# The product of step size and input on GpSimd instead of VectorE, in a chunked selective scan

## What was changed

In VectorE's program the product of `dd[:, 0]` (the step size) and `xin` (the input) leaves slot 3; GpSimd does it ahead of its multiplication of slot 5, after waiting for the step size and for the input of that chunk. VectorE's first subtraction, in slot 4, waits for the product by semaphore. GpSimd's program now also runs, for that product alone, in the periods in which it has no chunk to multiply.

```diff
@@ -242,10 +242,17 @@
                 nc.gpsimd.memset(cz[k][:], 0.0).then_inc(S["s_psz"], 1)
 
             def period(p, k, ls, p0):
-                l = ls[1]
-                if l is None:
-                    return
+                l, c, kx = ls[1], p + 2, (p0 + 2) % 3
                 for s in range(SLOTS):
+                    if s == 5 and ls[3] is not None:
+                        pool.wait_ge(S["s_dl"], c + 1)
+                        if ls[3] == 0:
+                            pool.wait_ge(s_xt[kx], thirds(c, p0 + 2) * 16)
+                        else:
+                            pool.wait_ge(S["s_xin"], c - (FIRST[1] - 1))
+                        nc.gpsimd.tensor_tensor(dd[:, 1, :], dd[:, 0, :], xin[kx][:], ALU.mult).then_inc(S["s_dd"], 1)
+                    if l is None:
+                        continue
                     t, es = s // 2, slice(32 * (s % 2), 32 * (s % 2) + 32)
                     now = hb[k][:, t, :, es]
                     if t == 0:
@@ -311,10 +318,9 @@
                         dve.wait_ge(S["s_rz"], c + 1)
                         wait(dve, S["s_p2"], c, c0)
                         nc.vector.tensor_tensor(dd[:, 0, :], zt[:], rz[:], ALU.add).then_inc(S["s_dl"], 1)
-                        dve.wait_ge(S["s_dl"], c + 1)
-                        nc.vector.tensor_tensor(dd[:, 1, :], dd[:, 0, :], xin[kx][:], ALU.mult).then_inc(S["s_dd"], 1)
                     if s == 4:
                         dve.wait_ge(S["s_p0"], c + 1)
+                        dve.wait_ge(S["s_dd"], c + 1)
                         nc.vector.tensor_tensor(dd[:], dd[:], d3[:, 0], ALU.subtract).then_inc(S["s_r1"], 1)
                     if s == 5:
                         dve.wait_ge(S["s_p1"], c + 1)
```

## The computation

```python
def _ssm_layer(x, A_log, Dp, W_dbc, W_dt, b_dt):
    A = -jnp.exp(A_log)
    dbc = jnp.einsum('ble,ce->blc', x, W_dbc)
    delta, Bm, Cm = jnp.split(dbc, [DT_RANK, DT_RANK + N_STATE], axis=-1)
    delta = jax.nn.softplus(jnp.einsum('blr,er->ble', delta, W_dt) + b_dt)
    dA = jnp.exp(delta[..., None] * A)
    dBx = (delta * x)[..., None] * Bm[:, :, None, :]
    ...  # h[t] = dA[t] * h[t-1] + dBx[t]
    y = jnp.einsum('blen,bln->ble', hs, Cm)
    return y + Dp * x
```

## Where the time went without the edit

| | before |
|---|---|
| median of 3 runs | 8820.09 us (8819.26 to 8822.33) |
| the profiled execution, its own time | 8822.68 us |
| its span in the profile | 8820.9 us |
| VectorE busy | 7978.6 us (90%) |
| TensorE busy | 7529.7 us (85%) |
| ScalarE busy | 7433.9 us (84%) |
| GpSimd busy | 6288.8 us (71%) |
| line 315, VectorE, 263 products | 613.5 us, 2333 ns each |
| line 260, GpSimd, 2624 multiplications | 6246.5 us, 2385 ns each |

### Profiler output for the unedited kernel

The page is one execution under the profiler, slowest core; times in us unless marked ns, Lnnn a source line. Parts: engine busy times, 40 slices in busy tenths (PEclk is TensorE's granted clock), DMA queues, the critical chain, the costliest instruction groups (busy, mean ns, idle before and its releaser), DMA issues. The chain is left out here.

```text
span 8820.9 us, 153763 instructions
## 1 busy us (share of the span) xinstructions
PE 7529.7 (85%) x35582; PEld 2412.9 (27%) x35582; DVE 7978.6 (90%) x7889; ACT 7433.9 (84%) x22265; POOL 6288.8 (71%) x2673
## 2 busy tenths in 40 slices
PE   7888888888888888888888888888888888859979
PEld 2222222222222222222222222222222222216645
DVE  7999999999999999999999999999999999963358
ACT  8999999999999999999988888888888888833322
POOL 6888888888888888888777777777777777730000
PEclk9999999999999999999999999999999999995569
DMA  0000000000000000000000000000000000010000
GB/s 17 14 15 15 14 15 15 14 15 15 14 15 15 14 15 15 14 15 15 21 24 25 24 26 24 24 25 26 24 24 26 25 24 24 24 35 0 0 0 15
DMA packets 341609, 159.55 MB, mean 18 GB/s; under 512 B 123746, under 2 KB 340997, under 8 KB 341126
## 3 DMA queue, kind: packets, MB, share of 16 engines
q1 hardware_dynamic: 341126, 155.26, 6.8%
HBM read 56.53 MB, written 33.95 MB: 10 GB/s over the span
## 5 line engine op out<-in xcount | busy, mean ns | idle before, releaser
L260 POOL TENSOR_TENSOR h<-h 128x1024 f32<-128x1024 f32 x2624 | 6246.5, 2385 | 1494.3 <-DVE h L293 1322.2
L382 ACT ACTIVATE h<-psD,at 128x160 f32<-128x160 f32 x16832 | 6210.5, 549 | 227.9 <-PE psD L472 141.7
L288 DVE TENSOR_TENSOR psX<-psX,bt 128x1024 f32<-128x1024 f32 x2630 | 3222.9, 1225 | 188.7 <-PE psX L411 177.4
L293 DVE TENSOR_TENSOR h<-h,psX 128x1024 f32<-128x1024 f32 x2630 | 3210.3, 1221 | 90.9 <-POOL h L257 0.4
L472 PE MATMUL psD<-row,sel 6*128 6x320 bf16 x8416 | 3018.3, 455 | 77.8 <-ACT h L382 45.2
L485 PE MATMUL psC<-h,cz 128*32 128x320 f32 x16832 | 2725.5, 741 | 8.1 <-DVE h L293 4.2
L411 PE MATMUL psX<-row,sel 6*128 6x512 bf16 x5260 | 1595.0, 603 | 865.2 <-DVE h L293 846.5
L472 PEld LDWEIGHTS psD<-row,sel 6*128 6x128 bf16 x8416 | 866.0, 107 | 2094.6 <-ACT h L382 1761.6
L393 ACT ACTIVATE ysb<-psC 128x320 f32<-128x320 f32 x2104 | 1098.6, 522 | 43.6 <-PE psC L485 29.1
L411 PEld LDWEIGHTS psX<-row,sel 6*128 6x128 bf16 x5260 | 270.9, 99 | 2523.0 <-DVE h L293 1604.3
L485 PEld LDWEIGHTS psC<-h,cz 128*32 128x32 f32 x16832 | 423.8, 140 | 830.0 <-ACT ysb L393 470.8
(11 more groups left out here) (116 smaller groups left out, 4094.7 us busy)
## 6 DMA issues: line engine op xcount, KB each, us to landing
row<-d SPq DMA_DIRECT2D x1578, 40.0 KB
y<-ysb SPq DMA_DIRECT2D x2630, 8.0 KB
yld<-y SPq DMA_DIRECT2D x112, 160.0 KB, 2.4
xin<-xT_in SPq DMA_DIRECT2D x150, 80.0 KB, 1.8
xprev<-xT_in SPq DMA_DIRECT2D x75, 160.0 KB, 2.5
x<-xin SPq DMA_DIRECT2D x113, 80.0 KB, 2.2
xprev<-x SPq DMA_DIRECT2D x37, 160.0 KB, 2.6
out<-ob SPq DMA_DIRECT2D x12, 256.0 KB, 2.3
```

The costliest lines, as they stand in the source:

```text
L260: nc.gpsimd.tensor_tensor(now, now, before, ALU.mult).then_inc(S["s_u"], 1)
L288: nc.vector.tensor_tensor(psX[:, s % 2], psX[:, s % 2], b_t, ALU.mult).then_inc(S["s_m"], 1)
L293: nc.vector.tensor_tensor(now, now, psX[:, s % 2].rearrange("p e n -> p n e"), ALU.add).then_inc(S["s_h"], 1)
L382: nc.scalar.activation(hb[ke][:, :, :, e], psD[ring(ke, i)][:, (e % 2) * COLS:(e % 2 + 1) * COLS].rearrange("p (t n) -> p t n", t=T), ACT. ...
```

## Timing with the edit

Faster: a run takes 1.1% less time than it did.

The changed kernel takes 8720.33 us (8718.85 to 8725.27), against 8819.67 us (8818.85 to 8822.33) before: a ratio of 0.9888, with a 95% interval of 0.9871 to 0.9905. It is faster, by 99 us, where 240 us were forecast; the time lies inside the range.

The account below looks back on a forecast made before the run. VectorE was taken to set the pace where the change acts, with ScalarE capping the gain. Gains of 150 us in the first layer and 90 us later sum to 240 us, giving 8580 us, between 8400 and 8830.

Parts of the forecast that it names:

- The product was slow because of GpSimd: VectorE's product of step size and input: takes 2.34 us, not 0.32, waiting for a GpSimd multiplication begun 0.19 us earlier.
- GpSimd's price, 0.5 us a chunk, and its room: The product on GpSimd: estimated 0.5 us, at most 0.92, fitting in the 2.66 us GpSimd stood idle.
- The first subtraction would wait 0.5 to 0.9 us behind GpSimd's multiplication of slot 5, which ends later now: VectorE's first subtraction: GpSimd's fifth multiplication ends some 0.8 us later, leaving VectorE a net gain of 1.4 to 1.8 us a chunk.
- 150 us in the first layer: First layer: gain capped by ScalarE, which leaves 1.7 us a chunk; 1.0 us taken over 150 chunks.
- 90 us in the two later layers: Later layers, ScalarE 89% busy: gain of 0.8 us a chunk over 113 chunks, as part of the chunks miss the gap.
- The way to the slower side: First subtraction: a late ScalarE copy makes it wait 2.35 us; 263 such chunks give 8925 us; chance of slower 0.18.

## Looking back

### Why the prediction was right in direction and wrong in size

The kernel became 99 us faster because a stall of VectorE went away and came back in another place. The stall that went: the product took 2.35 us a chunk, since it started behind a GpSimd multiplication and waited for its end. The stall that came: VectorE's second subtraction of a chunk, which needs the second of ScalarE's two copies, now starts 0.09 us behind GpSimd's eighth multiplication and takes 2.59 us instead of 0.48, in 111 of the 113 chunks of the later two layers and in 47 of the 150 of the first. With that subtraction one slot later the changed kernel took 8266.8 us instead of 8720.3; with GpSimd held back until it is done, 8380.3 us. Moving it in the kernel before brought nothing (8829.1 us).

- **The product was slow because of GpSimd: right.** With the product left on VectorE and GpSimd's sixth multiplication held until it was done, the product took 0.325 us and the kernel 8697.4 us. So the gain of the change can be had by order alone, with the product on VectorE. Both kernels have the stall of the second subtraction; whether the product's engine matters once that is gone was not tried.
- **GpSimd's price, 0.5 us a chunk, and its room: right.** It measured 0.527 us.
- **The first subtraction would wait 0.5 to 0.9 us behind GpSimd's multiplication of slot 5, which ends later now: about right.** In the later layers it takes 0.646 us instead of 0.483, and waits 0.28 us for ScalarE's copy (25.9 us over 93), 0.44 us together; in the first layer it is 0.863 us and 0.10, so 0.48. In the later layers more than half of it is the wait for the copy, and not for GpSimd.
- **150 us in the first layer: the size was right (158 us), by luck.** The prediction found that ScalarE's busy time leaves 1.7 us a chunk and took 1.0 of them, without saying why 1.0. ScalarE wasn't what held the gain there: with the second subtraction in slot 6 the first layer ended another 105 us earlier. That is 263 us earlier than in the kernel before, 1.75 us a chunk, with ScalarE 97% busy. What held it was the second subtraction: its mean there rose from 0.483 to 1.196 us, and 0.71 us over 150 chunks is 107 us.
- **90 us in the two later layers: wrong, and the step that failed.** They lost 55.2 us. The prediction knew that a subtraction could land behind GpSimd's next multiplication and wait 2.35 us, but it considered the first one only, took it as a matter of part of the chunks, and put the second at nothing. The first is safe, since GpSimd's added product makes its sixth multiplication still run when the first subtraction comes, which then slips in behind it. The second isn't. Counted over the later chunks (4600 to 7100 us) from the start of VectorE's addition ahead to the start of its multiplication behind, the stretch with the product shrank from 3.76 to 1.37 us, the one with the first subtraction grew from 1.54 to 2.07, and the one with the second from 1.54 to 3.91. So 2.39 us came back, and 0.53 and 2.37 were lost: 0.51 us a chunk, where the layers lost 0.49 (55.2 over 112). Without the second subtraction's stall (GpSimd held back until it is done) the same layers took 178.1 us less than in the kernel before (3234.9 instead of 3413.0): without that stall the gain there was about twice the 90 us.
- **Why the second copy is late now.** ScalarE's two copies lie 3.11 us apart before and after, with exponentials between them. While VectorE stood still at the product, ScalarE got ahead, and its second copy was there 1.4 us before it was needed. Without that stall VectorE follows the first copy at once and reaches the second subtraction about 0.18 us too early. GpSimd, released by the same addition, uses that gap. This order is read from the timelines; the same came about with the product on VectorE and its stall removed, but no run moved a copy.
- **The way to the slower side** that the prediction named, a subtraction behind GpSimd's next multiplication in each chunk, was the right mechanism at the neighbouring instruction; it came in nearly all later chunks and about a third of the first layer's.

### What to carry to other kernels

When an instruction of VectorE takes far longer than its shape does elsewhere in the same trace (here 2.34 us against 0.32), look for the GpSimd instruction whose end it follows; before moving it to another engine, try to order the two by a semaphore. When such a stall is removed, go through all the later instructions of that kind in the loop and ask for each which of its inputs arrives last and what GpSimd does in the gap: an input that was early only because of the stall will be late without it. Here the stall landed where one event, VectorE's sixth addition, released GpSimd while VectorE itself still had to wait for ScalarE.

### What the runs showed of the hardware

- A blocked VectorE instruction is shown as busy: VectorE was 90% busy before and after, although 2.0 us of each product before and 2.1 us of each second subtraction in the later layers after were waiting. Its busy share didn't show the room that a run at 8266.8 us then used.
- VectorE gets in between two GpSimd multiplications that follow each other without a gap: the first subtraction, issued at 6521.46 during the first of a pair that takes 4.90 us, is done after 0.64 us and doesn't wait for the second. An instruction that is waiting pays the rest of one multiplication; one that comes just after a start pays all of it. That made a delay of 0.09 us cost 2.1 us.
- In the other order the price here was small: GpSimd's multiplication takes 2.52 to 2.56 us instead of about 2.36 when a subtraction of VectorE has started just ahead of it.
- Not every VectorE instruction beside a GpSimd multiplication is held up: VectorE's addition, one of whose two inputs lies in PSUM, took 1.22 us while GpSimd stood idle (6519.98 in the kernel before) and 1.22 us within a pair of multiplications (6520.03 in the kernel after).
